# A transformer-like chain of four blocks on one core: a reordered ScalarE program in the pooled-attention stage

## The diff under test

Four things are reordered; no operation is added or taken away. (1) ScalarE evicts the keys of batch 0 before it normalises the rows of batch 1, not after. (2) In batches 0 to 2 it takes feature chunks 0 and 1 of the next batch between the inverses of chunks 0, 1 and those of chunks 2, 3, where all features came after both. (3) In the last batch it splits the first two dense matrices and the first two turned tiles between the two pairs of inverses; the turned tiles came after both and ahead of the split. (4) TensorE turns tiles 2 and 3 after the fourth contraction step of the last product v, not after the third, and VectorE makes their low parts ahead of the refinement of the second pair, not between its refinement and its gains.

```diff
--- before.py
+++ after.py
@@ -1237,7 +1237,7 @@
                     if k == 1:
                         pe.wait_ge(pooled.s_step["ka"], pooled.step("ka", BATCH - 2, KC - 1, pooled.SECOND) + 1)
                         turn0.turn(pe, 0, [A, B, A, B], norm0.s_row, tiles=(0, 1))
-                    elif k == 2:
+                    elif k == 3:
                         turn0.turn(pe, 0, [A, B, A, B], norm0.s_row, lambda t: pe.wait_ge(turn0.s_lo, t - 1), (2, 3))
 
                 pooled.products(pe, "v", BATCH - 1, h, ROWS, pooled.s_hlo, between=early_turn)
@@ -1484,9 +1484,9 @@
                     pooled.query(act, 0, m)
                 for m in range(KC):
                     pooled.query_high(act, 0, m)
-                pooled.first_normalise(act, 1)
                 for m in range(KC):
                     pooled.key(act, 0, m)
+                pooled.first_normalise(act, 1)
 
                 def softmax(b, split=None):
                     for pair in PAIRS:
@@ -1497,17 +1497,16 @@
                                 pooled.query_high(act, split, m)
                         pooled.inverses(act, "ka", b, pair)
 
-                def first_softmax(b):
+                for b in range(BATCH - 1):
                     for m in range(KC):
                         pooled.exponential(act, "qa", b, m)
-                    for pair in PAIRS:
-                        pooled.inverses(act, "qa", b, pair)
-
-                for b in range(BATCH - 1):
-                    first_softmax(b)
-                    for k in range(KC - 1):
+                    pooled.inverses(act, "qa", b, (0, 1))
+                    for k in (0, 1):
                         pooled.feature(act, b + 1, k)
                         pooled.feature_high(act, b + 1, k)
+                    pooled.inverses(act, "qa", b, (2, 3))
+                    pooled.feature(act, b + 1, 2)
+                    pooled.feature_high(act, b + 1, 2)
                     pooled.feature(act, b + 1, KC - 1)
                     for m in range(KC):
                         pooled.value(act, b, m)
@@ -1525,10 +1524,13 @@
                         norm0.normalise(act, b - 1)
 
                 last = BATCH - 1
-                first_softmax(last)
-                turn0.high(act, 0, (0, 1))
+                for m in range(KC):
+                    pooled.exponential(act, "qa", last, m)
+                pooled.inverses(act, "qa", last, (0, 1))
                 act.wait_ge(s_scales, 48)
                 dense.split_hi(act, 0, (0, 1))
+                turn0.high(act, 0, (0, 1))
+                pooled.inverses(act, "qa", last, (2, 3))
                 turn0.high(act, 0, (2, 3))
                 for m in range(KC):
                     pooled.value(act, last, m)
@@ -1969,8 +1971,8 @@
                 pooled.gained(dve, "qa", last, (0, 1))
                 turn0.low(dve, 0, (0, 1))
                 pooled.totals(dve, "qa", last, (0, 1))
+                turn0.low(dve, 0, (2, 3))
                 pooled.reciprocals(dve, "qa", last, (2, 3))
-                turn0.low(dve, 0, (2, 3))
                 pooled.gained(dve, "qa", last, (2, 3))
                 pooled.totals(dve, "qa", last, (2, 3))
                 for t in range(TPB):
```

## What the kernel has to compute

```python
h = (x - mu) * rsqrt(var + eps) * ln_g + ln_b
query, keys, values = lin(h, Wq, bq), lin(h, Wk, bk), lin(h, Wv, bv)
qw = exp(lin(query, Wqa, bqa) * scale);  qw = qw / cumsum(qw, axis=1)
pooled_query = cumsum(qw * query, axis=1)
mixed_keys = pooled_query * keys
kw = exp(lin(mixed_keys, Wka, bka) * scale);  kw = kw / cumsum(kw, axis=1)
x = layernorm(x + cumsum(kw * mixed_keys, axis=1) * values)
x = layernorm(x + dense_ffn(x))      # gate, up and down with dequantised weights
# then an attention over four lags with convolutions, and a mixture of 8 experts
```

## The kernel as it stood

| what | value |
|---|---|
| median of 3 runs | 2995.16 us (2993.76 to 2995.3) |
| the profiled execution, its own time | 2994.31 us |
| its span in the trace | 2992.5 us |
| TensorE busy | 2947.5 us, 98% of the span |
| VectorE busy | 1808.6 us, 60% |
| ScalarE busy | 1233.2 us, 41% |
| GpSimd busy | 1141.6 us, 38% |
| chain that ended last | TensorE 91%, VectorE 5%, ScalarE 2%, GpSimd 1%, issue 1% |

### Its profile

The page is one execution under the profiler, slowest core; times in us unless marked ns, Lnnn a source line. Parts: engine busy times, 40 slices in busy tenths (PEclk is TensorE's granted clock), DMA queues, the critical chain, the costliest instruction groups (busy, mean ns, idle before and its releaser), DMA issues.

```text
span 2992.5 us, 38121 instructions
## 1 busy us (share of the span) xinstructions
PE 2947.5 (98%) x13984; PEld 2458.4 (82%) x13984; DVE 1808.6 (60%) x2569; ACT 1233.2 (41%) x2639; POOL 1141.6 (38%) x785
## 2 busy tenths in 40 slices
PE   7999999999999999999999999999999999999998
PEld 6787888888888888888888888788888888888887
DVE  6788533333589999999999999832222222222224
ACT  5555221221466666666666666632111111211112
POOL 5786332222334444444444444622322222322222
PEclk9999999999999999999999999999999999999999
DMA  3000110000132222222222223210100000010001
GB/s 132 1 22 22 45 43 22 21 22 7 52 90 71 61 71 61 64 68 61 72 77 68 64 62 86 66 64 22 38 26 22 21 22 22 22 43 22 1 1 57
DMA packets 61898, 135.39 MB, mean 45 GB/s; under 512 B 9232, under 2 KB 9616, under 8 KB 60560
## 3 DMA queue, kind: packets, MB, share of 16 engines
q1 hardware_dynamic: 61712, 132.95, 14.4%
HBM read 90.71 MB, written 8.65 MB: 33 GB/s over the span
## 4 chain that ended last, share of the span: by engine, by line
PE 91%; DVE 5%; ACT 2%; POOL 1%; issue 1%; DMA 0%; SPq 0%; POOLq 0%; DVEq 0%; ACTq 0%
PE B L44 7%; PE A L44 7%; PE A L46 7%; PE A L45 7%; PE B L46 7%; PE B L45 7%; PE S L44 6%; PE S L45 6%; PE S L46 6%; PE OP L44 5%; PE OP L45 5%; PE OP L46 5%; PE S L1190 2%; PE T L1206 2%; PE O L1200 2%; PE T L44 2%
## 5 line engine op out<-in xcount | busy, mean ns | idle before, releaser
L686 POOL TENSOR_TENSOR ffn_in_lo<-ffn_inner,ffn_in_hi 128x512 fp32r<-128x512 f32 x192 | 250.1, 1303 | 1079.9 <-ACT ffn_in_hi L682 1079.9
L682 ACT ACTIVATE ffn_in_hi<-ffn_inner 128x512 fp32r<-128x512 f32 x192 | 121.4, 633 | 532.2 <-DVE ffn_inner L698 356.0
L44 PE MATMUL S<-xT_hi,ffn_w_hi 128*128 128x512 f32 x768 | 299.2, 390 | 0.0
L46 PE MATMUL S<-xT_hi,ffn_w_lo 128*128 128x512 f32 x768 | 298.8, 389 | 0.0
L45 PE MATMUL S<-xT_lo,ffn_w_hi 128*128 128x512 f32 x768 | 298.8, 389 | 0.0
L698 DVE TENSOR_TENSOR ffn_inner<-B,ffn_gated 128x512 f32<-128x512 f32 x64 | 44.2, 691 | 296.8 <-PE B L46 275.9
L698 DVE TENSOR_TENSOR ffn_inner<-S,ffn_gated 128x512 f32<-128x512 f32 x64 | 44.3, 691 | 291.0 <-PE S L46 284.4
L1833 POOL TENSOR_TENSOR lag_rnorm<-lag_norm,minus_half 128x8 f32<-128x8 f32 x64 | 105.5, 1648 | 297.2 <-DVE lag_norm L2086 297.2
L44 PE MATMUL B<-xT_hi,lag_w_hi 128*128 128x512 f32 x512 | 206.5, 403 | 0.5 <-DVE lag_c L1880 0.5
L46 PE MATMUL B<-xT_hi,lag_w_lo 128*128 128x512 f32 x512 | 200.8, 392 | 0.0
L44 PE MATMUL A<-xT_hi,lag_w_hi 128*128 128x512 f32 x512 | 200.7, 392 | 0.0
(11 more groups left out here) (421 smaller groups left out, 8058.9 us busy)
## 6 DMA issues: line engine op xcount, KB each, us to landing
lag_raw<-in_head_weights SPq DMA_DIRECT2D x64, 256.0 KB, 4.6
lag_b_row<-lag_b_scratch SPq DMA_DIRECT2D x64, 256.0 KB, 3.2
lag_rot_q<-lag_r SPq DMA_DIRECT2D x128, 128.0 KB, 2.3
lag_rot_k<-lag_r SPq DMA_DIRECT2D x128, 128.0 KB, 2.3
ffn_raw<-in_expert_gate SPq DMA_DIRECT2D x16, 512.0 KB, 3.5
ffn_raw<-in_expert_up SPq DMA_DIRECT2D x16, 512.0 KB, 4.4
ffn_raw<-in_expert_down SPq DMA_DIRECT2D x16, 512.0 KB, 5.3
ffn_raw<-in_dense_gate SPq DMA_DIRECT2D x8, 512.0 KB, 3.5
```

Source lines behind the costliest of these rows:

```text
L44: pe.matmul(out, lh, rh, start=first and k == 0, stop=False)
L46: done = pe.matmul(out, ll, rh, start=False, stop=last and k == n - 1)
L682: act.activation(self.in_hi[t % 2][:, f, :], self.inner[f], ACT.Copy).then_inc(self.s_hhi, 1)
L686: pool.tensor_tensor(self.in_lo[t % 2][:, f, :], self.inner[f], f32(self.in_hi[t % 2][:, f, :]), ALU.subtract).then_inc(self.s_hlo, 1)
```

## Expected

TensorE was taken to bound the kernel, with VectorE's chain limiting what removed waits win in the pooled stage. Gains of 6.9 + 1.6 + 0.9 = 9.4 us gave 2985.8 us, between 2981.5 and 2990.5.

## Measured

The edit hardly moved the run time (-0.32%).

The kernel after takes 2985.8 us, median of 9 runs (2984.18 to 2987.89), against 2995.16 us before: a ratio of 0.9968 with a 95% interval of 0.9959 to 0.9977, so 6.9 to 12.3 us are won. The profiled execution after has a span of 2985.7 us, TensorE busy 2946.9 us (99%), VectorE 1809.7 us, ScalarE 1232.3 us, GpSimd 1139.4 us. TensorE's busy time is only 0.6 us shorter than before, and its idle time 6.2 us.

A forecast was written before the change was run, and what follows sets the result against it.

The forecast's parts named there:

- the keys of batch 0: Pooled stage, batch 0: TensorE's 5.8 us key wait and the slow clock behind it go, 8.2 us won, net 6.9 us.
- the moved features in batches 1 and 2: Batches 1 and 2: feature waits of 2.6 and 1.2 us go, but only 0.8 us per batch is won, 1.6 us.
- the last batch: Last batch, up to the seam: the 4.3 us wait almost goes, but only VectorE's idle microsecond is won, 0.9 us.
- the give-back of 1.3 us: Batch 0: features 0 and 1 hold back the second pair's inverses, VectorE stalls some 2 us, 1.3 us lost.
- The way to a slower kernel: VectorE stalls 2.1 us in all four batches, new seam wait some 6 us with clock drop: 2998 us; slower, chance 0.03.

## Looking back

### Why the prediction was right in its sum and where a step missed

The forecast was 2985.8 us, and that is the measured median. It was built of three terms: the keys of batch 0, 6.9 us (8.2 us won, 1.3 us given back because the moved features hold up the inverses); the moved features in batches 1 and 2, 1.6 us; the last batch, 0.9 us. The first and the last came about as forecast, the middle one did not come at all, and the agreement to the tenth is luck.

**The main cause, and right:** the keys of batch 0 evicted ahead of the next batch's rows. Before, ScalarE waited until 39.3 us for GpSimd's bias to begin a normalisation, and evicted the keys only behind it. TensorE, done with product k at 37.1 us, waited 5.8 us for a bank; then it ran its next twelve matmuls at about half the full clock, most of them 0.63 us long for 0.39 us later. In the kernel before:

```profile
39.29 2.93 ACT L521 ACTIVATE pool_xn<-x_tok,norm_x_bias,norm_x_rstd 128x512 f32<-128x512 f32 x4 [10.10 <-POOL norm_x_bias L514]
42.12 0.67 ACT L256 ACTIVATE pool_kf<-T,pool_col 128x512 f32<-128x512 f32 x1
...
42.93 0.77 PE L44 MATMUL T<-pool_m_hi,pool_w_qa_hi 128*128 128x512 f32 x1 [5.79 <-ACT pool_kf L256]
```

With that swap alone the kernel took 2988.17 us against 2996.07 us, 7.9 us faster, of the 9.4 us of the whole. In its trace product qa starts 5.5 us earlier behind the first query, the wait, and the stretch behind it is 2.4 us shorter, the clock. The clock's share is not a fixed price: three traces have the wait, and there the slow clock lasted for 12, 8 and 13 matmuls, which from their starts is a loss of 2.5, 1.7 and 2.7 us.

**Right in direction, too large:** the give-back of 1.3 us. Features 0 and 1 ahead of the second pair's inverses hold VectorE up in batch 0. The stall is there: in the kernel after, VectorE sat 1.99 us before its second pair of reciprocals, where the estimate was some 2 us:

```profile
60.69 1.29 DVE L364 TENSOR_TENSOR pool_mixed<-S,pool_mixed 128x512 f32<-128x512 f32 x2 [1.99 <-ACT S L298]
```

But it cost less than the 1.3 us charged. From the start of product qa to batch 0's first scan of product ka it took 0.8 us longer with the features alone moved, 0.2 us of it a longer stretch of slow clock, so 0.6 us; with the features put back in the kernel after it took 0.3 us less.

**The step that failed:** the gain of the moved features in batches 1 and 2. It was forecast that GpSimd's last low part, which product q needs next and which was ready at 137.0 us, would come 0.8 us earlier in each of the two batches, 1.6 us in all. It won nothing: the distance between the batches' first scans of product ka was 60.58 us before and 60.75 and 60.67 us after, and the features moved alone gave a ratio of 1.0001 (0.9992 to 1.0011). TensorE's waits show where the time went. In batch 1 before, it waited 1.3 and 0.6 us for features, and then began the last step of product q at 137.05 us, right behind the low part. In the kernel after it waited for low parts instead, 0.3 us and then 1.7 us, 2.0 us for 1.9 us. The last step of product q, before and after:

```profile
137.05 0.50 PE L44 MATMUL T<-pool_h_hi,pool_w_q_hi 128*128 128x512 f32 x1
```

```profile
131.88 0.50 PE L44 MATMUL T<-pool_h_hi,pool_w_q_hi 128*128 128x512 f32 x1 [1.72 <-POOL pool_h_lo L311]
```

The reasoning took the end of VectorE's last scan as fixed at 133.4 us and let GpSimd's two operations follow at once. In the kernel after, GpSimd was idle for 1.2 us until the first of VectorE's last two scans was done, and its two results then took 3.4 us beside the second scan, where two without a scan beside them take 2.5 us. Both engines slow each other, so VectorE's chain and GpSimd's queue move together. From a batch's first ka scan (at 85.90, 80.56 and 78.58 us) to the end of the last low part (137.0, 131.8 and 129.7 us) it is 51.1 us before, 51.3 us after, and 51.1 us with GpSimd's first low part put one place later. Three orders of the same work give one length, and product q waits for its end. That every order of this work would take as long is not shown; these three do.

The two misses, 1.6 us not won and a give-back 0.7 to 1 us smaller, cancelled in part. From the traces the terms read 7.9 us for the keys, 0.3 to 0.6 us lost in batch 0, 0.3 us lost in batches 1 and 2 together, and 1.1 us won in the last: about 8.2 us, where 9.4 us were forecast and lie between the medians, with an interval of 6.9 to 12.3 us. The remaining microsecond is not explained: each kernel has one profiled execution, and executions of the same kernel differ by 3 us and more.

**Right in size, and the wait only in part:** the last batch. It was said that the wait of 4.3 us on the turned tiles would nearly go and yet only 0.9 us be won, because VectorE is busy up to the seam. Won were 1.1 us: the distance from the first scan of product ka in batch 2 to that in batch 3 was 69.85 us and became 68.74 us; with the reordering of the last batch alone it was 68.72 us, and the kernel took 2994.31 us against 2996.07 us, which is not clear of no difference. TensorE still ran for 5.2 us at a granted clock of 0.50 there, from 246.1 us on, as it had from 247.5 us on before, so the slow matmuls behind the wait were not won. The wait itself shrank less than said, to 2.7 us: VectorE's gains before the low parts took 3.45 us instead of 1.28 us for two, beside GpSimd's split of the dense weights, as the kernel after shows:

```profile
239.35 3.45 DVE L376 TENSOR_TENSOR pool_mixed<-pool_expw,pool_mixed 128x512 f32<-128x512 f32 x2
...
239.36 5.66 POOL L605 TENSOR_TENSOR ffn_w_lo<-ffn_raw,ffn_w_hi 128x1024 fp32r<-128x1024 f32 x2
...
242.72 0.68 DVE L431 TENSOR_TENSOR xT_lo<-A,xT_hi 128x512 fp32r<-128x512 f32 x1
```

The way to a slower kernel, at 2998 us, needed a stall of VectorE in each batch and a new wait of some 6 us at the seam. The longest wait at the seam is 2.7 us, and the stall occurs in batch 0 only; in the later ones VectorE starts the second pair of reciprocals with no idle time before it.

### What to carry to other kernels

A wait of the bounding engine is worth its length only if what it waits for next is already done. Before counting such a wait, find the next semaphore on its path and ask what sets that; here the keys' wait had nothing behind it, while behind the features' waits stood a low part that landed at 137.00 us, 0.1 us after product q could have used it. Where two engines that slow each other feed the path, measure from the common start to the common end, as an operation moved earlier on one may only lengthen the other. And an in-order engine should take what is ready before what still waits, which a swap of two loops achieved here.

### What the runs showed of the hardware

**VectorE and GpSimd slow each other, often by a whole operation.** Two gains of VectorE, each reading two tiles of SBUF, took 1.28 us with GpSimd idle and 2.45 us beside one GpSimd operation of 1.31 us; the difference, 1.17 us, is nearly that operation. A pair of scans took 2.33, 3.42 or 4.47 us. VectorE's reciprocals, which read a PSUM bank and one SBUF tile, took 1.25 to 1.29 us for two wherever they stood, also beside GpSimd's gains. GpSimd pays too: one of its results took 2.13 us beside VectorE's scans, where the same kind of operation alone takes 1.3 us. The Trainium skill, in "SBUF — State Buffer", section "SBUF: two separate sides", calls the pair of ports that the two share "an **exclusive lock**, not a bandwidth split", held for a whole instruction, and names VectorE operations with two SBUF inputs among those that take it. The traces agree: in these pairs the extra time comes in steps of 1.0 to 1.2 us, about one operation of the other engine; where the two overlap otherwise there are values between, such as 2.71 us for two gains in batch 0 of the kernel after. Who wins differs between executions of the same order: in the kernel with the keys alone VectorE's last gains and scans of batch 1 took 1.29 and 3.39 us, against 2.37 and 4.48 us before, and two of GpSimd's results 4.76 us against 3.08 us. The next low parts came later by it, TensorE waited 0.7 us for one, and the batch came out 0.7 us longer, 61.3 us.

**A short wait can cost the clock, but not in every execution.** Before, and in the kernel with only the last batch changed, TensorE waits 1.3 and 0.6 us in batch 1 until ScalarE has read the first features out of banks A and B. The stretch behind them, first in the kernel before and then in the other:

```profile
124.60:129.00 4.40, 4.38 (x26) 3.80 (x27) 4.40 (x7) 4.37 (x8) 4.40 (x4) 1.00 0.02 4
```

```profile
124.50:129.50 5.00, 5.00 (x20) 4.00 (x20) 5.00 (x6) 4.38 (x8) 5.00 (x5) 0.66 0.02 3
```

The same code ran at a granted clock of 1.00, which is 2.4 GHz, once; the other time the stretch had 0.66, a mean of both levels, 1.2 and 2.4 GHz. The batch took 60.58 us and 61.91 us. The slow matmuls begin 1 us behind the second wait, and they came in batches 1 and 2 of this one kernel; in three other profiled kernels the same two waits were not followed by any. The Trainium skill, in "TensorE: Matmul & The Clock Gate", section "What's actually happening", says that "the default state is throttled, and activity releases the throttle"; with that rule agree the slow matmuls behind the long wait for the keys, at 0.52, and the traces here add that a wait of 1.9 us in two pieces is followed by them only sometimes.

So moving the features may still spare an execution such a dip. In the profiles at hand batches 1 and 2 took 60.56 to 60.75 us in all three kernels with the features moved; of the four others one took 61.9 us, by the clock, and one 61.3 us, by the wait on a low part. Whether that makes their times steadier was not tested.
